# Step sizes of a scan in two batches, centred weights by one product, and a new order in attention, in a four-layer kernel on one core

**Profile.** One profiled execution on the slowest core, in us unless ns is written; L12 is line 12 of the kernel. 1 busy time (PEld: TensorE's weight loads), 2 busy tenths in 40 slices (PEclk: granted clock), 3 DMA queues, 4 the chain that ended last, 5 costly groups with the idle time before them and its releaser, 6 DMA issues.

```text
span 596.0 us, 10944 instructions
## 1 busy us (share of the span) xinstructions
PE 504.2 (85%) x3111; PEld 409.2 (69%) x3111; DVE 470.4 (79%) x1726; ACT 283.2 (48%) x608; POOL 327.8 (55%) x384
## 2 busy tenths in 40 slices
PE   7999699999988888768688796597999988789991
PEld 2455487778867676656565585497888987678881
DVE  2477768999998989968484687678999987799974
ACT  3455365556445444214344563444566555445530
POOL 6458057555678787765570578346888232133332
PEclk9699799999999999788799997878999999999997
DMA  7600099992000000134365895112122000000111
GB/s 213 196 2 2 15 279 286 286 287 64 19 10 31 15 28 19 33 91 144 108 194 169 257 277 164 54 36 72 50 59 72 2 1 1 1 2 19 36 36 53
DMA packets 74155, 54.87 MB, mean 92 GB/s; under 512 B 5614, under 2 KB 69614, under 8 KB 74095
## 3 DMA queue, kind: packets, MB, share of 16 engines
q1 hardware_dynamic: 68976, 41.58, 23.5%
q0 software_dynamic: 5120, 12.59, 7.3%
HBM read 19.70 MB, written 34.45 MB: 91 GB/s over the span
## 4 chain that ended last, share of the span: by engine, by line
PE 38%; DVE 25%; issue 15%; POOL 14%; DMA 3%; ACT 3%; SPq 0%; DVEq 0%; POOLq 0%; ACTq 0%
POOL z_rows L532 6%; PE ps L1760 4%; PE ps L1762 3%; PE ps L1761 3%; DMA g_rows<-slot_g 3%; PE ps L2126 2%; PE ps L2192 2%; POOL shared_buf L545 2%; POOL rstds L517 2%; PE ps L1777 2%; DVE ZT_lo L1128 2%; DVE X L1109 2%; PE ps L2194 2%; DVE rstats_t L1147 2%; DVE work L1411 2%
## 5 line engine op out<-in xcount | busy, mean ns | idle before, releaser
L545 POOL DMA_INDIRECT shared_buf<-g_rows,back x64 | 63.3, 989 | 38.8 <-DMA g_rows<-slot_g 16.3
L532 POOL DMA_INDIRECT z_rows<-Z,dest x64 | 64.4, 1006 | 22.2 <-issue 16.6
L752 ACT ACTIVATE Z<-X,shift,rstds 128x128 f32<-128x128 f32 x128 | 53.3, 483 | 20.7 <-DVE shift L1073 12.1
L517 POOL TENSOR_TENSOR rstds<-vars_t,mhalf 128x4 f32<-128x4 f32 (+1 forms) x24 | 31.2, 1300 | 55.5 <-DVE vars_t L1096 29.9
L1760 PE MATMUL ps<-w_hi,ZT_hi 128*128 (+1 forms) x110 | 47.3, 430 | 12.4 <-DVE ZT_lo L1554 10.6
L918 ACT ACTIVATE half_tanh<-ps 128x256 f32<-128x256 f32 x78 | 29.5, 383 | 44.8 <-PE ps L1762 43.2
L1562 DVE SCALAR_TENSOR_TENSOR slot_g<-half_tanh,ps 128x256 f32<-128x256 f32 x78 | 31.5, 416 | 21.2 <-ACT half_tanh L918 10.4
L522 POOL TENSOR_TENSOR res_rstd<-rvar,mhalf 128x4 f32<-128x4 f32 x24 | 25.2, 1052 | 38.5 <-DVE rvar L1164 38.5
L1762 PE MATMUL ps<-w_hi,ZT_lo 128*128 (+1 forms) x110 | 41.8, 380 | 0.0
L1761 PE MATMUL ps<-w_lo,ZT_hi 128*128 (+1 forms) x110 | 41.3, 375 | 0.0
L1942 PE MATMUL ps<-dtx,Edec 128*128 128x64 f32 x256 | 34.5, 279 | 1.9 <-DVE tails L1510 1.8
(11 more groups left out here) (311 smaller groups left out, 1609.8 us busy)
## 6 DMA issues: line engine op xcount, KB each, us to landing
z_rows<-zero SPq DMA_DIRECT2D x34, 512.0 KB, 6.7
g_rows<-slot_g SPq DMA_DIRECT2D x38, 256.0 KB, 2.8
slot_zs<-z_rows SPq DMA_DIRECT2D x78, 64.0 KB, 1.9
X<-in_x SPq DMA_DIRECT2D x4, 512.0 KB, 6.2
RES<-in_W1T SPq DMA_DIRECT2D x4, 512.0 KB, 5.3
out<-X SPq DMA_DIRECT2D x8, 256.0 KB, 2.3
z_rows<-Z,dest POOLq DMA_INDIRECT x64, 2.3
shared_buf<-g_rows,back POOLq DMA_INDIRECT x64, 3.3
```

Of the source, the lines that this page charges most:

```text
L517: pool.tensor_tensor(rstds[:, 0:k], vars_t[:, 0:k], mhalf[:, 0:k], ALU.pow).then_inc(zpow_made, 1)
L532: pool.indirect_dma_start(z_rows[group(i)], bass.IndirectOffsetOnAxis(ap=dest[:, i, k, c:c + 1], axis=0), Zr[i % 4][:, c], None).then_inc( ...
L545: pool.indirect_dma_start(got[:, c, k], None, g_rows[group(i)], bass.IndirectOffsetOnAxis(ap=back[:, i, k, c:c + 1], axis=0))\
L752: act.activation(dst[:, c], X[:, i, c], ACT.Identity, bias=shift[:, c:c + 1], scale=rstds[:, k, c:c + 1]).then_inc(z_made, 1)
```

**Timings so far.**

| | us |
|---|---|
| median of 3 runs (lowest to highest) | 595.05 (594.37 to 597.12) |
| the profiled execution, its own time | 597.79 |
| span in its profile | 596.0 |
| busy: TensorE, VectorE, GpSimd, ScalarE | 504.2, 470.4, 327.8, 283.2 |

**Reference program.**

```python
# scan
dt = softplus(dt_raw + dt_bias)                 # 4 heads per token, dt_raw from the input projection
dA = exp(-exp(A_log) * dt)
# experts: h = x @ W1[e].T + b1[e], x being a layer norm without weights
# attention
normed = (x - mu) * rsqrt(var + eps) * ln_w + ln_b
hv, qk = silu(normed @ Wh + bh), silu(normed @ Wqk + bqk)
v, gate = split(hv)
quad_q, lin_q, quad_k, lin_k = (qk * qk_w[h] + qk_b[h] for h in range(4))
attn = causal(relu(quad_q @ quad_k.T / 32 + rel_bias) ** 2)          # within a group of 32
lin_kv = exclusive_cumsum(lin_k.T @ v / 32)                          # over the groups
out = (gate * (attn @ v + lin_q @ lin_kv)) @ Wout + bout + x
```

**Modification.** In the opening stage dt is collected, softened, summed and split in two batches of 16 tiles: the first batch inside the passes 4 to 7, the second behind them. The weights are centred by one product with a centring matrix (identity less 1/128) that is accumulated with the bias row, and read from the bank; VectorE's addition and TensorE's fillers in the passes go. The variances and shifts of the input move from GpSimd to VectorE; GpSimd keeps the power. The conversions of other weights (`other_weights`) move on VectorE from before the last two passes to behind the second batch's steps; the bias products move on TensorE from before the cumulative sums to between the first pair products and the first chunk. In attention two of the four variants are made on ScalarE, behind the second gate, and the output product runs behind the first state product and expert output.

```diff
 # VectorE, opening
-            dve.wait_ge(fold_made, i + 1)
-            dve.tensor_tensor(w1[:, i, :], w1[:, i, :], bank(par), ALU.add).then_inc(folded, 1)
+            def stage0(i):
+                if i + 2 < SEQS:
+                    bn_stats(0, i + 2)
+                if i + 1 < SEQS:
+                    scales0(i + 1)
+                if i + 2 < SEQS:
+                    vars0(i + 2)
+                ...
+                lo(0, i, XT_lo[:, i, :], XT_hi[:, i, :])
+                if i == 4:
+                    dt_in(0)
+                if i == 5:
+                    dt_steps(0)
+                if i == 6:
+                    cum_parts(0)
+                if i == 7:
+                    parts_rows(0)
+                if i > 0:
+                    w1lo(i - 1)
...
+            for i in range(SEQS):
+                stage0(i)
+            dt_in(1)
+            w1lo(SEQS - 1)
+            dt_steps(1)
             other_weights()
-            stage0(SEQS - 2, 0, last=True)
-            stage0(SEQS - 1, 1, last=True)
...
             convA(0, 1)
+            cum_parts(1)
             convA(0, 2)
...
             convA(0, 3)
             xcA(0, 0, 0)
             xcA(0, 0, 1)
+            parts_rows(1)
             add_biases()
             gzA(0, 0, 0)
             gzA(0, 0, 1)
 # TensorE, opening
-            def stage0(i, par):
-                keep_busy(2, 6)
+            def stage0(i):
                 zT(0, i)
...
-                pe.matmul(bank(par), negavg, w1[:, i, :], start=True, stop=False)
-                pe.matmul(bank(par), avgrow, b1r[:, i, :], start=False, stop=True).then_inc(fold_made, 1)
-                keep_busy(3, 6)
+                if i > 1:
+                    pe.wait_ge(w1lo_made, i - 1)
+                pe.matmul(bank(i % 2), centre, w1[:, i, :], start=True, stop=False)
+                pe.matmul(bank(i % 2), avgrow, b1r[:, i, :], start=False, stop=True).then_inc(fold_made, 1)
+                if i == 6:
+                    dt_cum(0)
+                if i == 7:
+                    parts_T(0)
...
             projA(0, 0)
             projA(0, 1)
-            bias_products()
-            keep_busy(10, 3)
-            pe.wait_ge(step_v, 17)
...
+            dt_cum(1)
             for k in range(2, 6):
                 projA(0, k)
...
             pairsA(0, 0)
-            pe.wait_ge(rows_moved, 16)
+            pe.wait_ge(cumexp_made, 6)
+            parts_T(1)
+            bias_products()
+            pe.wait_ge(rows_moved[0], 16)
...
             chunk_in(0, 0, 0)
 # bias_products
                     pe.matmul(dst, lnb_avg, w4[:, part], start=True, stop=False)
-                    pe.matmul(dst, avgrow, b4r[:, part], start=False, stop=False)
-                    pe.matmul(dst, negavg, w4s[:, part], start=False, stop=True)
+                    pe.matmul(dst, avgrow, b4r[:, part], start=False, stop=True)
 # ScalarE, attention
+            def variants(i, par):
+                act.wait_ge(cact_made, i * 5 + 1)
+                if i > 0:
+                    act.wait_ge(o_made, (i - 1) * 2)
+                for k in (3, 1):
+                    act.activation(qv[par][:, k], qkf[:], ACT.Identity, bias=qkb[:, k:k + 1], scale=qkw[:, k:k + 1])\
+                       .then_inc(actvar_made, 1)
...
                     siluC(i + 1, 1 - par, 3)
+                    variants(i + 1, 1 - par)
 # VectorE, attention
-                for k in (2, 0, 3, 1):
+                for k in (2, 0):
                     dve.tensor_scalar(qv[par][:, k], qkf[:], qkw[:, k:k + 1], qkb[:, k:k + 1], ALU.mult, ALU.add)\
 # TensorE, attention
                     accT_B(t, 0)
                     accT_B(t + 1, 1)
-                if i > 0:
-                    outC(i - 1, SEQS + i + 2)
                 pe.wait_ge(lkt_made, i + 1)
                 kvC(i, par, 0)
                 if moe:
                     moe_out(t, 4)
+                if i > 0:
+                    outC(i - 1, SEQS + i + 2)
+                if moe:
                     accT_B(t + 2, 0)
```

More of the change, by code:

```diff
@@ L247, in build @@
         set_v, set_t, set_a, set_g = sem("set_v"), sem("set_t"), sem("set_a"), sem("set_g")
-        parts_written, rows_moved, out_stored = sem("parts_written"), sem("rows_moved"), sem("out_stored")
+        parts_written, rows_moved = ([sem(f"{n}{b}") for b in range(2)] for n in ("parts_written", "rows_moved"))
+        out_stored = sem("out_stored")
         x_new, stats_made, mv_made, scale_made, z_made = (
@@ L345, in gate_at, with partsT_bank @@
             return [(i, step - CH * (i + 1)) for i in range(SEQS)]
+        def partsT_bank(b):
+            return (bank(6)[0:HALF, 0:3 * P // 2], bank(2)[0:HALF, P:P + 3 * P // 2])[b].bitcast(BF16)
         def resB_done(engine, i):
@@ L405, in _ @@
             sp.wait_ge(fillers, 1)
[L406 to L410, removed]
+            for b in range(2):
+                half = slice(b * HALF * 3 * P, (b + 1) * HALF * 3 * P)
+                sp.wait_ge(parts_made, 6 * b + 6)
+                sp.dma_start(parts_scratch[half].rearrange("(p q n) -> p q n", q=3, n=P), cpartsT[b])\
+                  .then_inc(parts_written[b], 16)
+                sp.wait_ge(parts_written[b], 16)
+                sp.dma_start(parts[0:3 * HEADS, b * NT // 2:(b + 1) * NT // 2, :],
+                             parts_scratch[half].rearrange("(t r n) -> r t n", r=3 * HEADS, n=P)).then_inc(rows_moved[b], 16)
             sp.wait_ge(shifted_made, 2 + len(set(BUCKETS[16:])))
@@ L748, in z @@
                         act.wait_ge(zT_made, HI_AT[stage] + (i - 1 if stage == 2 else i))
+                if stage == 1 and i == 2:
+                    act.wait_ge(parts_written[1], 16)
+                if stage == 1 and i == 3:
+                    act.wait_ge(parts_made, 12)
                 dst = Zr[z_ring(stage, i)]
-                k = 1 if stage in (0, 2) else 0
+                rstd, bias = (rstds0[:, i % 2, 1], shift0[:, i % 2]) if stage == 0 else (rstds[:, 1 if stage == 2 else 0], shift[:])
                 for c in tiles:
-                    act.activation(dst[:, c], X[:, i, c], ACT.Identity, bias=shift[:, c:c + 1],
-                                   scale=rstds[:, k, c:c + 1]).then_inc(z_made, 1)
+                    act.activation(dst[:, c], X[:, i, c], ACT.Identity, bias=bias[:, c:c + 1],
+                                   scale=rstd[:, c:c + 1]).then_inc(z_made, 1)
             def input_z(i, c, made):
@@ L777, in w1_part, with dt_exp, cum_exp @@
             def w1_part(i):
[L778 to L782, removed]
+                act.wait_ge(fold_made, i + 1)
+                act.activation(w1_hi[:, i, :], bank(i % 2), ACT.Copy).then_inc(w1hi_made, 1)
+            def dt_exp(b):
+                act.wait_ge(step_v, 17 * b + 2)
+                act.activation(sm[b][:, 1], sm[b][:, 0], ACT.Abs).then_inc(step_a, 1)
+                act.wait_ge(step_a, 2 * b + 1)
+                act.activation(sm[b][:, 2], sm[b][:, 1], ACT.Exp, scale=-1.0).then_inc(step_a, 1)
+            def cum_exp(b):
+                part = slice(b * SEQS // 2, (b + 1) * SEQS // 2)
+                act.wait_ge(cum_copied, 2 * b + 2)
+                for dst, src in ((ecum_t, sm[b][:, 3]), (etail_t, sm[b][:, 4]), (dec_t, bank(CUM_BANKS[b])[:, HALF:2 * HALF])):
+                    act.activation(dst[:, part].rearrange("p s c h -> p (s c h)"), src, ACT.Exp).then_inc(cumexp_made, 1)
+            def stage0(i):
+                if i > 1:
                     act.wait_ge(dt_made, i - 1)
                 hi(0, i, XT_hi[:, i, :])
-                if not last:
+                if i + 1 < SEQS:
                     z(0, i + 1)
+                if i == 4:
+                    dt_exp(0)
+                if i == 6:
+                    cum_exp(0)
                 w1_part(i)
             z(0, 0)
[L790 to L795, removed]
-            stage0(SEQS - 1, 1, last=True)
[L798 to L801, removed]
+            for i in range(SEQS):
+                stage0(i)
+            dt_exp(1)
             def tapA(i, half):
@@ L817, in _ @@
                 tapA(0, half)
[L819 to L825, removed]
+            cum_exp(1)
             def tanhA(i, half, par, free):
@@ L1016, in stageC @@
                     hi(3, 1, ZT_hi[1][:], cproj_made, 5 * SEQS)
-            for n in (0, 2, 3, 1, 4):
+            for n in (0, 2, 3):
+                siluC(0, 0, n)
+            variants(0, 0)
+            for n in (1, 4):
                 siluC(0, 0, n)
@@ L1346, in _ @@
[L1346 to L1352, removed]
+                dve.tensor_tensor(w1_lo[:, i, :], bank(i % 2), w1_hi[:, i, :].bitcast(F32), ALU.subtract).then_inc(w1lo_made, 1)
+            cb = lambda a: a.unsqueeze(1).to_broadcast([P, NT // 2, HEADS])
@@ new lines, in _, with step, dt_in @@
+            th3 = lambda a: a.rearrange("p (t h) -> p t h", h=HEADS)
+            steps = [0]
+            def step(ins):
+                steps[0] += 1
+                ins.then_inc(step_v, 1)
```

(98 more changed lines are left out.)

183 lines of the change are left out of this document (70 added, 113 removed).

**Predicted.** TensorE was taken to pace the opening's passes and to idle in attention for a split on VectorE, 94% busy there. 595 + 5.5 (opening) - 4.8 (attention) gave about 596 us, range 588.5 to 601.5 us.

**After the run.** New time over old: 1.0127, so slower.

The changed kernel took 611.09 us in the median of ten runs (598.09 to 614.59), the kernel before 594.76 us beside it (591.60 to 599.95). The ratio of the two is 1.0127, with a 95% interval of 1.0067 to 1.0188; it compares for each kernel the runs within 1.5% of its fastest, so it is smaller than that of the medians. The change made the kernel slower, by 1.3% in that comparison (0.7 to 1.9%), and made its time scatter more. The scatter goes with TensorE's clock: the fastest run had a mean granted clock of 0.939, the slowest of 0.904. The profiled execution took 604.69 us, span 603.0 us, clock 0.920 (before: 596.0 us, 0.945).

The account below looks back on a forecast made before the run.

Parts of the forecast that it names:

- a loss of 5.5 us in the opening: Opening, passes and the stretch behind them: a net loss of 4 to 7 us, taken as 5.5 us.
- The passes give up 4 us without the fillers and VectorE's addition: Opening passes: each falls from 4.36 to about 3.5 us without fillers; six passes give up some 4 us.
- The first batch's steps take 4 to 5 us of that back: Pass 5: 15 dependent VectorE steps, about 0.3 us each, ahead of the weight split freeing TensorE's bank; 4 to 5 us lost.
- Conversions of 3.4 us offset by a second chain 2 to 3 us shorter: Behind the passes on VectorE: both changes ahead of the convolution; projections start at about 67 us as before.
- Bias products 2.5 to 5 us and 1.8 us behind them: Between pair products and first chunk: 2.5 us at full clock, nearly 5 at half; VectorE's additions and gates 1.8 us more.
- the rival of 589 us: Opening breaks even or gains if first batch's steps hide and bias products run at full clock; faster by over 0.5%: chance 0.29.
- Attention, 4.8 us: State product and expert output fill TensorE's 1.07 us idle: 0.88 us in four passes, 0.43 us in three, together 4.8 us.

**Why the prediction was wrong.**

The forecast was 596 us, no change, from a loss of 5.5 us in the opening and a gain of 4.8 us in attention. Measured were 611.09 us in the median against 594.76, and a ratio of 1.0127 (1.0067 to 1.0188) for the comparable runs.

The main cause of the slowdown is the opening: in the profiled executions the third chunk of the scan starts at 94.5 us instead of 82.8, 11.7 us later, about twice the loss that was foretold. Serial VectorE and TensorE work was put where TensorE has nothing else to do, and behind its waits of 4.58, 8.39 and 1.73 us it ran at half clock. The largest part shown is the work that now stands behind the last pass: with the weight conversions and the bias products put back, in a kernel that also had the passes' fillers (products on a constant), the time fell from 611.20 to 599.30 us, and the stretch from the last pass to the third chunk from 44.2 to 36.5 us. The other part is the first batch's dependent steps inside the passes: with 11 of 15 left out, pass 6, the last but one, took 3.9 us instead of 11.8. What these steps cost in the end is less sure. In that kernel TensorE waited 3.21 us one pass later instead, and from the start of pass 6 to the third chunk it took 52.5 us against 54.0 in the changed kernel; its third chunk at 86.6 us came mostly from first passes that happened to run at the full clock. With the steps cut and the displaced work put back together, in a kernel with fillers, this stretch took 43.3 us, against 38.4 before the change. The parts can't simply be added, since each also changes the clock that follows.

Point by point:

- The passes give up 4 us without the fillers and VectorE's addition: right. Pass 6 began at 40.4 us instead of 44.4.
- The first batch's steps take 4 to 5 us of that back: under-sized. TensorE's wait was 4.58 us as foreseen (1.7 us of it one step that ran 1.86 us beside GpSimd memsets), but behind it the clock was at 1.2 GHz, and products of 1.02 us took 2.04. Pass 6 took 11.8 us instead of 4.4, a loss of 7.4 us; the passes ended 3.4 us late instead of about even. This is the step that failed: the wait was priced, the clock behind it was not. The Trainium skill, page "TensorE: Matmul & The Clock Gate", section "HAM oscillation — how this bites in real kernels", tells of products that come back at the lower clock after a wait; these rows agree.
- Conversions of 3.4 us offset by a second chain 2 to 3 us shorter, so that the projections start at about 67 us: the chain was 3.9 us shorter (4.1 us instead of 8.0), the conversions took 5.35 us, since three small instructions ran 1.0 to 1.2 us each beside GpSimd's, and the projections began at 72.0 us. Of these 4.7 us, 3.4 are the delay of the passes.
- Bias products 2.5 to 5 us and 1.8 us behind them: right in sum. From the pair products to the first chunk's product it is 9.3 us (76.7 to 86.0) instead of 3.5 (72.6 to 76.1), a loss of 5.8: the bias products took 3.2 us at the full clock, the wait behind them 1.73 us, and the first chunk ran at half clock after it. The next two chunks lost another 1.7 us at half clock (8.4 us instead of 6.7), not foreseen. The bias products did run at the full clock, as the rival of 589 us had it; the first batch's steps did not hide, which it needed too.
- So the opening's loss of 11.7 us is 3.4 us in the passes (about 0.5 foretold), 1.3 us from there to the projections (none foretold), 5.2 us from there to the first chunk (4.3 to 6.8 foretold) and 1.7 us in the next two chunks (none foretold). The misses of the first and the last are the clock behind a wait.
- Attention, 4.8 us: right in size, in part by luck. It was 6.6 us between the two profiled executions; with the attention half of the change alone the kernel took 593.48 us against 598.44. Three passes with expert work gave 1.2 us together (48.6 instead of 49.8 us) where 0.88 us each was foretold, since TensorE now waited up to 0.83 us for VectorE ahead of the scores; the last passes gave 1.3 us, as foretold. The other 4.0 us came at the start of the stage, where 0.88 us was priced and where the clock differed too (0.93 against 0.87); how much of it is the clock was not separated.
- The rest of the 7.0 us between the two spans (11.7 lost, 6.6 gained) are 2 us lost between the third chunk and attention's start; the low clock fell at other times there in the two executions, but that this is the cause was not shown.
- Single runs of the changed kernel went up to 614.59 us at a mean clock of 0.904. With the clock at full or at half, 2 x (1 - clock) x span estimates the time at half clock: 118 us there, 96 us in the profiled execution, 73 us in the fastest, and 66 us in the kernel before in its profile. A line through twelve runs gives 0.38 us of time for each us at half clock. That shows the clock goes with the scatter; it does not show which wait set it. So of the 16.3 us between the medians, the stretches account for the 7.0 us of the profiled executions only.
- The rival explanation, that taking the fillers out lowered the clock, fell: with the fillers back in the passes the clock there was that of before (0.90), yet the kernel took 611.20 us, and the kernel with 11 of the first batch's steps left out had the full clock up to the end of pass 6 without a filler in the passes.

Still open: how the low clock at the very start of the passes comes and goes between executions, and what the first batch's steps alone cost. With the steps cut and the displaced work put back, 4.9 us of loss are left from pass 6 to the third chunk; a wait of 3.23 us in the last pass, for a weight split behind the conversions on VectorE, is in them, but no run took this wait away.

**What to carry to other kernels.**

A wait of TensorE is priced with what follows it: in this kernel the work behind a wait of 4.58 us ran at half clock, and took 6.5 us instead of 3.4. A chain of small dependent steps moved "into" a busy stage is not hidden if the engine that runs it in order also frees another engine's buffer; look for the next release behind it in that queue. Work that was hidden is not free to move: before putting it behind a chain, ask who waits on the instruction that follows it. And where the clock of a first stretch differs between executions (pass 6 began anywhere from 34.1 to 48.1 us here), measure an edit from a point behind that stretch, not by the total alone.

**What the runs showed of the hardware that was not expected.**

Small instructions of VectorE lasted until one of GpSimd's ended. The two engines' timelines of the changed kernel, first GpSimd, then VectorE:

```profile
41.96 1.80 POOL L583 MEMSET parts<- 128x2048 f32 x1
43.70 0.52 POOL L584 MEMSET headrows<- 128x512 bf16 x1
...
63.48 1.52 POOL L620 TENSOR_TENSOR work<-work,taps 128x511 f32<-128x511 f32 x1 [13.89 <-ACT taps L828]
65.08 1.08 POOL L620 TENSOR_TENSOR work<-work,add 128x510 f32<-128x510 f32 x1
66.24 1.08 POOL L620 TENSOR_TENSOR work<-work,z 128x509 f32<-128x509 f32 x1
```

```profile
42.15 0.23 DVE L1397 SCALAR_TENSOR_TENSOR tails<-tails 128x64 f32<-128x64 f32 x1
42.41 1.86 DVE L1398 TENSOR_SCALAR tails<-tails 128x64 f32<-128x64 f32 x1
...
62.22 0.19 DVE L1398 TENSOR_SCALAR Z<-Z 128x64 f32<-128x64 f32 x1
```

The same step (L1398) took 0.19 us in the second batch and 1.86 us in the first, where it began under one GpSimd memset and ended at 44.27 us, with the next (44.22); the step before it, with two inputs from memory, ran under the first memset in 0.23 us. The addition on one column that took 1.22 us (63.80 to 65.02) ended with GpSimd's own addition at 65.00, and the two conversions of 1.19 and 1.00 us behind it ended with GpSimd's next two. The Trainium skill, page "SBUF — State Buffer", section "SBUF: two separate sides", says that the two engines share a pair of ports as an exclusive lock, taken by VectorE's two-port modes, and by operations with two inputs only against a GpSimd operation that reads: both rows fit that, though no row shows in which mode L1398 ran. Which VectorE instructions are hit depends on where GpSimd's fall: in the kernel before, its three additions ran beside three of the softplus steps, which took 1.14 to 1.25 us instead of 0.30; with the conversions put back into the passes, beside the split of the sums, which took 3.8 us instead of 1.5.

The clock of the first passes differed between executions of nearly the same instructions. TensorE was busy for all of the 17 us from 17 to 34 us in the changed kernel at a mean clock of 0.60; the kernel with 11 of the first batch's steps left out had 1.00 for its first 38 us, and the one with conversions and bias products put back 0.66 for 61 us.
